# A graph network of four layers: node rows finished inside the sweeps, and attention's small matmuls read from a fixed buffer

**Profiler page.** One profiled execution on the slowest core, in us unless ns is written; L12 is line 12 of the kernel. 1 busy time (PEld: TensorE's weight loads), 2 busy tenths in 40 slices (PEclk: granted clock), 3 DMA queues, 4 the chain that ended last, 5 costly groups with the idle time before them and its releaser, 6 DMA issues. The chain is left out here.

```text
span 6261.8 us, 149363 instructions
## 1 busy us (share of the span) xinstructions
PE 4717.4 (75%) x58935; PEld 3294.4 (53%) x58935; DVE 3616.6 (58%) x3920; ACT 2090.1 (33%) x5585; POOL 3076.3 (49%) x2864
## 2 busy tenths in 40 slices
PE   1555776777496958999848899867987889666764
PEld 1444665666353434444427888864544444356664
DVE  5877998888502046666667766771002000289997
ACT  0222225777200018988846655650000000000000
POOL 0000005888464717777615555544371636057775
PEclk9666998889798969999977777877998899789998
DMA  5886665777597929888824544436895989356664
GB/s 150 259 252 215 235 234 221 288 288 287 205 363 255 362 83 351 331 318 328 316 97 187 187 167 151 184 125 240 317 358 200 328 311 354 123 178 230 233 233 144
DMA packets 526191, 1516.56 MB, mean 242 GB/s; under 512 B 70918, under 2 KB 382280, under 8 KB 459208
## 3 DMA queue, kind: packets, MB, share of 16 engines
q1 hardware_dynamic: 433226, 1355.76, 59.8%
q0 software_dynamic: 65856, 102.87, 5.0%
q10 hardware_dynamic: 26656, 51.39, 2.2%
HBM read 1084.81 MB, written 425.00 MB: 241 GB/s over the span
## 5 line engine op out<-in xcount | busy, mean ns | idle before, releaser
L211 POOL DMA_INDIRECT gate_b<-mv_rows,mv_idx x1568 | 1780.8, 1136 | 517.0 <-issue 480.9
L1406 PE MATMUL ps_h<-ring,h 128*128 128x512 bf16 (+1 forms) x4116 | 865.4, 364 | 191.1 <-DMA ring<-adjT_s 151.1
L1406 PEld LDWEIGHTS ps_h<-ring,h 128*128 128x128 bf16 x4116 | 388.7, 100 | 635.7 <-issue 274.5
L3018 POOL TENSOR_TENSOR g_msg<-g_msg 128x455 f32<-128x455 f32 x343 | 470.4, 1378 | 395.1 <-DVE g_msg L2869 395.0
L2988 ACT ACTIVATE g_msg<-g_psg,g_expw 128x64 f32<-128x64 f32 x2401 | 532.1, 361 | 338.5 <-PE g_psg L2941 322.8
L1456 DVE COPY high<-ps_h 128x512 f32<-128x512 f32 x42 | 29.1, 692 | 1001.9 <-PE ps_l L1411 1001.9
L3277 POOL TENSOR_TENSOR q_msg<-q_msg 128x448 f32<-128x448 f32 x343 | 488.2, 1433 | 156.3 <-DVE q_msg L3188 156.3
L1445 ACT COPY low<-ps_l 128x448 f32<-128x448 f32 x42 | 22.4, 532 | 1613.9 <-PE ps_l L1411 1613.9
L841 POOL IOTA f_spare_i<- 128x8 int32 x1 | 0.1, 134 | 915.5 <-POOLq L106 915.5
L1411 PE MATMUL ps_l<-ring,h 128*64 128x448 bf16 x4116 | 445.4, 356 | 0.0
L196 POOL DMA_DIRECT2D mv_rows<-gate_d x196 | 111.4, 568 | 569.6 <-issue 485.7
(11 more groups left out here) (383 smaller groups left out, 10066.1 us busy)
## 6 DMA issues: line engine op xcount, KB each, us to landing
ring<-adjT_s SPq DMA_DIRECT2D x196, 1568.0 KB, 11.2
ring<-adj_s SPq DMA_DIRECT2D x98, 1568.0 KB, 11.1
adj_s<-m_strip SPq DMA_DIRECT2D x49, 1568.0 KB
adjT_s<-m_strip SPq DMA_DIRECT2D x49, 1568.0 KB
g_rows<-src_hot SPq DMA_DIRECT2D x49, 1568.0 KB, 10.6
g_rowd<-dloc_d SPq DMA_DIRECT2D x49, 1568.0 KB, 6.9
q_rows<-src_hot SPq DMA_DIRECT2D x49, 1568.0 KB, 6.6
q_gates<-gate_b SPq DMA_DIRECT2D x343, 224.0 KB, 3.2
```

The costliest lines, as they stand in the source:

```text
L211: nc.gpsimd.indirect_dma_start(gate_b, bass.IndirectOffsetOnAxis(ap=mv_idx[:, b, k:k + 1], axis=0), mv_rows[:, b, k * D:(k + 1) * D], None ...
L1406: nc.tensor.matmul(sums(ps_h[:, bank, h], h), h3[:, k, 0:P], moving(t, h), start=k == 0, stop=k == NT - 1)
L3018: nc.gpsimd.tensor_tensor(msg[:, b, 2, :], msg[:, b, 1, :], upper(b, 1), ALU.subtract).then_inc(last, 1)
```

**Timings so far.**

| what | value |
|---|---|
| time, median of 3 runs | 6240.73 us (6235.69 to 6282.45) |
| the profiled execution: its own time, its span | 6263.53 us, 6261.8 us |
| busy TensorE, VectorE, ScalarE, GpSimd | 75%, 58%, 33%, 49% |
| granted TensorE clock, mean | 0.855 of full speed |
| build, VectorE eviction of a unit | 1088 ns, 196 of them |
| build, ScalarE eviction with sum, without | 928 ns (343), 906 ns (147) |
| ScalarE's read of such a sum | 219 ns (343) |

**Reference program.**

```python
h = relu(layernorm(x)); x = x + L0(h)   # two graph convolutions
h = relu(layernorm(x)); x = x + L1(h)   # attention over the incoming edges
h = relu(layernorm(x)); x = x + L2(h)   # two convolutions, along and against the edges
h = relu(layernorm(x)); x = x + L3(h)   # messages gated by edge features, then a layernorm
# L0, each of its two convolutions, with relu after the first:
agg = segment_sum((x * norm_out)[src], dst) * norm_in;  y = agg @ W + b
# L2, each of its two, with relu after the first:
y = x @ w_self + b_self + 0.5*(mean_in(x) @ w_s2d + b_s2d) + 0.5*(mean_out(x) @ w_d2s + b_d2s)
# L1: softmax of logits per receiving node
unnorm = exp(logits - seg_max[dst]);  out = segment_sum(unnorm * edges, dst) / segment_sum(unnorm, dst)
```

**Patch.** It has four parts.

1. Four of the six sweeps (0, 1, 3, 5) get a tail. After each turn VectorE finishes that turn's seven node tiles: bias, positive part or addition to `x_sb`, normalisation, split. In these sweeps the seven turns of ScalarE and VectorE are unrolled. The phases between the sweeps go.
2. Pieces made inside a sweep go to a second table, `other`, which sweeps 1, 4 and 5 read in place of `h3`.
3. In attention, `peak` is laid out by receiving block, ScalarE copies the block's 196 numbers a partition to a buffer `near`, and TensorE's 49 small matmuls read that. VectorE's `pick_d`, `peaks_of` and first `hots_of` change places by one or two steps.
4. In the build, VectorE evicts units 8, 10 and 12 instead of 7, 9, 11 and 13; ScalarE the rest.

```diff
-        ON_DVE = (7, 9, 11, 13)
+        ON_DVE = (8, 10, 12)
...
-    def split(s):
+    def split(s, into=h3, nodes=slice(0, NT)):
...
+    def norm_nodes(s, nodes, mean, var, std, rstd, ask, rooted):
+        s.link(nc.vector.tensor_reduce(mean[:, nodes], x_sb[:, nodes, :], AX_X, ALU.add))
+        s.link(nc.vector.tensor_scalar_mul(mean[:, nodes], mean[:, nodes], 1.0 / D))
+        s.link(nc.vector.tensor_sub(h_sb[:, nodes, :], x_sb[:, nodes, :], each_of(mean)))
+        s.link(nc.vector.tensor_mul(t_sb[:, nodes, :], h_sb[:, nodes, :], h_sb[:, nodes, :]))
+        s.link(nc.vector.tensor_reduce(var[:, nodes], t_sb[:, nodes, :], AX_X, ALU.add))
+        s.link(nc.vector.tensor_scalar(var[:, nodes], var[:, nodes], 1.0 / D, EPS, ALU.mult, ALU.add))
+        ask()
+        rooted()
+        s.link(nc.vector.reciprocal(rstd[:, nodes], std[:, nodes]))
+        s.link(nc.vector.tensor_scalar_max(h_sb[:, nodes, :], h_sb[:, nodes, :], 0.0))
+        s.link(nc.vector.tensor_mul(h_sb[:, nodes, :], h_sb[:, nodes, :], each_of(rstd)))
...
+    def tail_nodes(dve, t, tail, s, nodes, turn):
+        if tail.add:
+            s.link(nc.vector.tensor_add(x, x, y))
+            s.link(nc.vector.tensor_add(x, x, bias))
+        else:
+            s.link(nc.vector.tensor_add(h, y, bias))
+            s.link(nc.vector.tensor_scalar_max(h, h, 0.0))
+            if tail.scale is not None:
+                s.link(nc.vector.tensor_mul(h, h, tail.scale[:, nodes].unsqueeze(2).to_broadcast([P, count, D])))
+        if tail.norm:
...
+            norm_nodes(s, nodes, t.mean, t.var, t.std, t.rstd, ask, rooted)
+        if tail.pieces:
+            split(s, other, nodes)
...
+            mine = other if n in (1, 4, 5) else h3
...
+            def every(eng, turn):
+                if tail is None:
+                    alternating(eng, turn)
+                else:
+                    for i in range(NBLK):
+                        turn(i, i % 2)
...
+                        if tail is not None:
+                            tail_nodes(dve, t, tail, s, slice(i * NB, (i + 1) * NB), i)
...
-    sweep(True, "L0_gnn_W1", norm_in, False)
+    sweep(True, "L0_gnn_W1", norm_in, False, Tail(["L0_gnn_b1"], False, scale=norm_out, pieces=True))
...
-    bias_phase("0a", ["L0_gnn_b1"], between)
-    sweep(True, "L0_gnn_W2", norm_in, False)
...
-    bias_phase("0b", ["L0_gnn_b2"], close0)
+    sweep(True, "L0_gnn_W2", norm_in, False, Tail(["L0_gnn_b2"], False, add=True, norm=True))
...
-    norm_phase("1", None, False)
...
-                                if u == 1:
-                                    pick_d(i, J + 1)
                                 if u == 2:
                                     peaks_of(i, J + 1)
+                                if u == 3:
+                                    pick_d(i, J + 1)
...
-                                if u == 3:
+                                if u == 4:
                                     hots_of(i, J + 2, slice(0, 12))
...
-                        own = peak[:].rearrange("p (s d) a -> p d s a", d=NT)
+                        pe.wait_ge(nears, number(i, J, 1))
                         for n in range(NT):
-                            rows = own[:, bass.ds(number(i, J), 1), n, :].rearrange("p d a -> p (d a)")
-                            mm = nc.tensor.matmul(tops[:, n, :], hot[J % 3][:, n // GP, :, n % GP], rows, start=True, stop=True,
+                            mm = nc.tensor.matmul(tops[:, n, :], hot[J % 3][:, n // GP, :, n % GP], near[:, n, :], start=True, stop=True,
...
+                    def nearest(i, J):
...
+                        mine = peak[:].rearrange("p (d s) a -> p d (s a)", s=NT)[:, bass.ds(number(i, J), 1), :]
+                        nc.scalar.copy(near[:].rearrange("p s a -> p (s a)"), mine.rearrange("p d f -> p (d f)")).then_inc(nears, 1)
...
-    bias_phase("2a", ["L2_gnn_b_s2d1", "L2_gnn_b_d2s1"], between2)
-    sage(2)
-    bias_phase("2b", ["L2_gnn_b_s2d2", "L2_gnn_b_d2s2"], close2)
-    norm_phase("3", None, False)
+    sage(1, Tail(["L2_gnn_b_s2d1", "L2_gnn_b_d2s1"], True, pieces=True))
+    sage(2, Tail(["L2_gnn_b_s2d2", "L2_gnn_b_d2s2"], True, add=True, norm=True))
```

More of the change, by code:

```diff
@@ L1207, in row_of, with each_of @@
         return a[name].rearrange("(a n) -> a n", a=1).to_broadcast([P, width])
-    def split(s):
+    def split(s, into=h3, nodes=slice(0, NT)):
         for part in range(3):
-            src = h_sb if part == 0 else t_sb
-            s.link(nc.vector.tensor_copy(h3[:, :, part * D:(part + 1) * D], src[:]))
+            src = (h_sb if part == 0 else t_sb)[:, nodes, :]
+            piece = into[:, nodes, part * D:(part + 1) * D]
+            s.link(nc.vector.tensor_copy(piece, src))
             if part < 2:
-                s.link(nc.vector.tensor_sub(t_sb[:], src[:], h3[:, :, part * D:(part + 1) * D]))
+                s.link(nc.vector.tensor_sub(t_sb[:, nodes, :], src, piece))
+    def norm_nodes(s, nodes, mean, var, std, rstd, ask, rooted):
+        count = nodes.stop - nodes.start
+        def each_of(row):
+            return row[:, nodes].unsqueeze(2).to_broadcast([P, count, D])
+        s.link(nc.vector.tensor_reduce(mean[:, nodes], x_sb[:, nodes, :], AX_X, ALU.add))
[9 more added lines that the diff above has]
+        s.link(nc.vector.tensor_mul(h_sb[:, nodes, :], h_sb[:, nodes, :], each_of(rstd)))
     def norm_phase(tag, scale, with_split):
@@ L1253, in build_program, with sweep @@
     sweeps = [0]
-    def sweep(in_edges, weight, scale, accumulate):
+    def sweep(in_edges, weight, scale, accumulate, tail=None):
         n = sweeps[0]
@@ L1261, in program, with __init__ @@
             if short:
-                sweep_short(n, in_edges, weight, scale, accumulate)
+                sweep_short(n, in_edges, weight, scale, accumulate, tail)
             else:
                 sweep_wide(n, wideT_d if in_edges else wide_rows, weight, scale, accumulate)
+                if tail is not None:
+                    end_phase()
+                    tail_phase(n, tail)
         either(program)
+    class Tail:
+        def __init__(self, biases, halves, scale=None, add=False, norm=False, pieces=False):
+            self.biases, self.halves, self.scale = biases, halves, scale
+            self.add, self.norm, self.pieces = add, norm, pieces
@@ new lines, in tail_tiles @@
+    def tail_tiles(c, n, tail):
+        class Tiles:
+            pass
+        t = Tiles()
+        t.rows = c.enter_context(nc.sbuf_tensor(f"tl_rows{n}", [P, len(tail.biases), D], F32))
+        if tail.norm:
+            t.mean, t.var, t.std, t.rstd = (
+                c.enter_context(nc.sbuf_tensor(f"tl_{x}{n}", [P, NT], F32)) for x in ("mean", "var", "std", "rstd"))
+        t.load, t.chain, t.asked, t.rooted = (sem(f"tl_{x}{n}") for x in ("load", "chain", "asked", "rooted"))
+        return t
@@ new lines, in tail_loads, with tail_root, tail_bias @@
+    def tail_loads(sp, t, tail):
+        for r, name in enumerate(tail.biases):
+            sp.dma_start(t.rows[:, r, :], row_of(name)).then_inc(t.load, 16)
+    def tail_root(act, t, nodes, turn):
+        act.wait_ge(t.asked, turn + 1)
+        nc.scalar.sqrt(t.std[:, nodes], t.var[:, nodes]).then_inc(t.rooted, 1)
+    def tail_bias(dve, t, tail, s):
+        dve.wait_ge(t.load, 16 * len(tail.biases))
+        if tail.halves:
+            s.link(nc.vector.tensor_add(t.rows[:, 0, :], t.rows[:, 0, :], t.rows[:, 1, :]))
+            s.link(nc.vector.tensor_scalar_mul(t.rows[:, 0, :], t.rows[:, 0, :], 0.5))
@@ new lines, in tail_nodes, with ask, rooted @@
+    def tail_nodes(dve, t, tail, s, nodes, turn):
+        count = nodes.stop - nodes.start
+        bias = t.rows[:, 0, :].unsqueeze(1).to_broadcast([P, count, D])
+        y, h, x = (table[:, nodes, :] for table in (y_sb, h_sb, x_sb))
+        if tail.add:
[6 more added lines that the diff above has]
+                s.link(nc.vector.tensor_mul(h, h, tail.scale[:, nodes].unsqueeze(2).to_broadcast([P, count, D])))
+        if tail.norm:
+            def ask():
+                dve.sem_inc(t.asked, 1)
+            def rooted():
+                dve.wait_ge(t.rooted, turn + 1)
+            norm_nodes(s, nodes, t.mean, t.var, t.std, t.rstd, ask, rooted)
+        if tail.pieces:
+            split(s, other, nodes)
@@ new lines, in tail_phase, with _ @@
+    def tail_phase(n, tail):
+        with ExitStack() as c:
+            t = tail_tiles(c, f"{n}w", tail)
+            with nc.Block() as block:
+                @block.sync
+                def _(sp):
+                    tail_loads(sp, t, tail)
+                @block.scalar
+                def _(act):
+                    if tail.norm:
+                        tail_root(act, t, slice(0, NT), 0)
+                    else:
+                        act.nop(nofuse=True)
+                @block.vector
+                def _(dve):
+                    s = Steps(dve, t.chain)
+                    tail_bias(dve, t, tail, s)
```

(77 more changed lines are left out.)

**Outcome.** Run time went down by 4.1%.

The changed kernel takes 5997.47 us (median of 3 runs, 5995.88 to 6000.6), against 6240.73 us: a ratio of 0.9592, 95% interval 0.9529 to 0.9656. That is 243 us less, where 170 us were forecast; the time lies under the forecast range. The traced execution of before was 6261.8 us long, some 20 us above its median, so lengths taken from the two traces add up to 267 us rather than 243.

The account below looks back on a forecast made before the run. It took VectorE's phases between sweeps, with other engines idle, and attention blocks, with TensorE busiest, as what counts. From 6241 us it took 100 for node phases and 70 for attention, build zero: about 6070 us, range 6015 to 6130.

Parts of the forecast that it names:

- Attention: the looped blocks were to run like the unrolled ones: Attention's gather: a fixed buffer brings looped blocks from 20.13 to 17.02 us, 75 us less 5 for ScalarE's copy.
- The build: Build's evictions: ScalarE takes one more per row (44 us), VectorE one fewer (53 us); bound unclear, counted zero.
- The node phases between the sweeps: Four VectorE stretches between sweeps, about 120 us: tails hide in six turns of seven, 5 us exposed each, gain 100 us.
- The rival: Tails cost 140 us against 120 removed, copy 15 without TensorE gain, build loses 44: 6320 us; slower by over 1%, 0.02.

**Why the forecast was wrong.**

The main cause of the measured gain is attention's gather, where two parts of the change work only together: the fixed buffer that TensorE's small matmuls read, and VectorE's new order. With both undone the kernel took 6135.5 us, against 5997.5 us with both: 138 of the 243 us. The forecast gave attention 70 us.

- **Attention: the looped blocks were to run like the unrolled ones, a gain of 24 x 3.1 us.** This step failed, in its size. (The gather works through 49 blocks of receiving nodes, 24 of them in a hardware loop.) Its mechanism was right as far as it went: 49 small matmuls that read a table at a register's address took 6.36 us, with a fixed address 1.38 us, and with the buffer alone (VectorE in its old order) looped blocks took 17.2 us, like the unrolled ones, and the kernel 6080.1 us, 55 us under the 6135.5 us without. That is less than the forecast 70 us, as the 3.1 us came from one pair of blocks: most looped blocks of the kernel before took 19.0 to 20.1 us. The larger miss is the other term: the forecast took the unrolled blocks' 17.0 us as the floor of a block. That was waits, not work. In the unrolled blocks of before, VectorE waited 39 us in 200, for a row of destinations ahead of a comparison, for TensorE's second group of small matmuls and for ScalarE's messages; in those of the changed kernel its waits are gone. Over all blocks it stood 77.6 us before that comparison, whose row had not yet come by DMA (3.6 us in the changed kernel), while the subtractions that GpSimd and TensorE needed stood behind it. The diff moved the comparison behind the reductions and the first one-hot tables a step later; the forecast listed neither in its sum. With the buffer in place, the old order put back cost 83 us (6080.1 against 5997.5), and nearly every block, looped or unrolled, goes at 15.3 us in the changed kernel. With the comparison alone put back the time was 6043.5 us; the tables alone were not put back, so how the two moves share the 83 us is not shown.
- **Why the new order could not be priced alone.** With the table reads kept, the new order brought nothing: 6135.7 against 6135.5 us. In the looped blocks, half of all, TensorE was busy 91% at a mean granted clock of 0.75, and VectorE waited 4.0 us a block for the slow reads instead of for the row. Unrolled blocks gained (15.3 us) and looped ones lost (20.9 us), so that the gather took 914.5 against 917.9 us.
- **One early wait is dear because VectorE works its instructions in order.** With the old order put back, VectorE waits 2.46 us before the comparison (at 3621.04 us), and the subtraction queued behind it starts only as the comparison ends (at 3622.81). The Trainium skill, "TensorE: Matmul & The Clock Gate", section "Architectural detail: the array is 16× 32×32, not 1× 128×128", says that VectorE's queue is strict FIFO. The trace agrees: no subtraction passes that comparison.
- **The build, counted as zero because either engine might bound it.** VectorE did. One unit fewer on VectorE cut a row of blocks from 12.55 to 11.4 us and TensorE's waits for VectorE's evictions from 35 us to under 1. With the four units put back alone the kernel took 6022.5 us, so they are worth 25 us there; with attention as before in both respects they were worth 46 us (6181.8 against 6135.5 us). The single runs of one such kernel lay up to 27 us apart, so the difference between the two is not settled. VectorE's last eviction of the build starts at 1573.9 instead of 1619.6 us, 46 us earlier; part of that was given back, because GpSimd's moves of gates now end that stage: the next phase starts 20 us after VectorE's last eviction instead of 7.
- **The node phases between the sweeps, counted as 100 us.** Right in mechanism, too large in size. The tails alone gave 69 us (6181.8 against 6251.0). Six tails of seven do hide: VectorE still idles 14 us or more behind each in the first two sweeps. The last one exposes 5 us. But a seam between sweeps shrank by 23 us, not 25: TensorE's gap ahead of the second sweep fell from 44.0 to 21.1 us, and what is left of it is the tail, the barrier and the first load of the second sweep. Differences of some 10 us in the sweeps' own length between executions could cover what remains; that was not settled.
- **The rival**, that the tails do not hide and the kernel gets slower, is refuted: with the tails alone it got 69 us faster.

Put on one after the other, from the 6251.0 us of the kernel before in the set of runs with the tails alone, tails, build and attention gave 69, 46 and 138 us, together 253 us. The 243 us are taken from the first set, in which the kernel before took 6240.7 us; its median differs between sets by up to 15 us.

**What to carry to other kernels.**

A period taken from the stretch without the fault is a floor only once it is known what bounds that stretch: look there for the engine that waits in front of others' work. In an engine that runs in order, put an instruction that waits for a transfer as late as its consumers allow, behind the instructions that other engines are waiting for. Two such faults on two engines of one chain may be worth far less alone than together (here 0 and 55 us against 138), so test them one at a time and together before either is dropped.

**What the runs showed of the hardware.**

- A small matmul whose moving operand is at a register's address was issued every 130 ns (6.36 us for 49), one at a fixed address every 28 ns (1.38 us). The layout of the table hardly mattered: with the register's address and the new layout the 49 took 6.54 us. With these reads kept in the changed kernel, the granted clock was 1.00 (2.4 GHz) ahead of one such stretch, 0.64 in it and 0.50 (the lower level, 1.2 GHz) in the 4.5 us behind it, where groups of 21 matmuls took 1.32 us; at 1.00 again they took 0.77 us. The mean granted clock in the looped blocks rose from 0.78 to 0.92 with the change.
- VectorE's one-hot comparisons in the build slow GpSimd's indirect transfers. Issuing one took 0.97 us while VectorE evicted units, and 3.1 to 4.1 us beside a 3.48 us comparison. The Trainium skill, "SBUF — State Buffer", section "🔬 SBUF: two separate sides", says that GpSimd cannot write the descriptors of a DMA that it issues while VectorE, in a two-port mode, keeps it out of the ports that the two share. The durations here would fit that, but no run shows in which mode the comparison works or that ports are the cause. A shorter build with as many comparisons leaves GpSimd less time free of them, and its moves came to end the stage.
